# A gated attention and feed-forward kernel: the split of the weights moved between engines and made in place

## The diff under test

There are eight slots, four of them held through the attention. A remainder now overwrites the raw piece in its own memory, so the ring of raw buffers is gone and a piece is loaded into its slot once the slot's former piece is used up. GpSimd makes the remainders of pieces 0 to 3 in the last four periods of the attention; VectorE those of pieces 4 to 7, one at the end of each of the steps n = 0 to 3; for pieces 8 to 11 (down) ScalarE writes hi and then the negative, rounded, over the raw piece, and a DMA issued by GpSimd adds the raw piece from HBM to it.

```diff
-W_SLOTS = 6
-EARLY_SLOTS = 2
-VECTOR_LO = (2, 3)
+W_SLOTS = 8
+EARLY_SLOTS = 4
+ADDED_LO = (8, 9, 10, 11)
...
-        w_raw = keep("w_raw", [P, RAW_RING, PIECE])
+        with ExitStack() as start:
+
+            w_early_raw = start.enter_context(nc.sbuf_tensor("w_early_raw", [P, EARLY_SLOTS, PIECE], F32))
+        w_early_lo = keep("w_early_lo", [P, EARLY_SLOTS, PIECE], F32R)
         w_early_hi = keep("w_early_hi", [P, EARLY_SLOTS, PIECE], F32R)
...
             def load_w(q):
                 kind, j = ORDER[q]
-                if q >= RAW_RING:
-
-                    wait_lo(sp, q - RAW_RING)
-                sp.dma_start(w_raw[:, q % RAW_RING, :], (w_gate, w_up, w_down)[kind][j]
-                             ).then_inc(w_loaded[q % RAW_RING], 16)
+                wait_slot(sp, q)
+                sp.dma_start(w_raw(q), (w_gate, w_up, w_down)[kind][j]).then_inc(w_loaded[q % W_SLOTS], 16)
...
-            pool.wait_ge(xn_ready, QT * (G + 1))
-            for q in range(EARLY_SLOTS, PIECES):
-                if q not in VECTOR_LO:
-                    split_lo(q)
+            for i, q in enumerate(ADDED_LO):
+                kind, j = ORDER[q]
+                pool.wait_ge(w_neg_ready, 4 * i + 4)
+                pool.dma_start(w_slot(q)[1], (w_gate, w_up, w_down)[kind][j], accum_op=ALU.add).then_inc(w_lo_added[i], 16)
...
-                    act.wait_ge(w_loaded[q % RAW_RING], 16 * (q // RAW_RING + 1))
-                    wait_slot(act, q)
-                act.activation(hi[:, s], w_raw[:, q % RAW_RING, s], ACT.Copy).then_inc(w_hi_ready, 1)
+                    act.wait_ge(w_loaded[q % W_SLOTS], 16 * (q // W_SLOTS + 1))
+                act.activation(hi[:, s], w_raw(q)[:, s], ACT.Copy).then_inc(w_hi_ready, 1)
+                if q in ADDED_LO:
+
+                    act.activation(lo[:, s], w_raw(q)[:, s], ACT.Copy, scale=-1.0).then_inc(w_neg_ready, 1)
...
-            for q in range(EARLY_SLOTS, EARLY_SLOTS + 4):
-                for n in range(4):
-                    round_w(q, n)
-
...
                                ACT.Tanh, scale=0.5).then_inc(tanh_done, 1)
+                if EARLY_SLOTS + n < PIECES:
+                    for part in range(4):
+                        round_w(EARLY_SLOTS + n, part)
                 if d == 0 and j >= 1:
 
                     act.wait_ge(kept_ready, j)
                     act.activation(kept_hi[:, j - 1, :, :], kept[:, :, :], ACT.Copy).then_inc(kept_hi_ready, 1)
-                if EARLY_SLOTS + 4 + n < PIECES:
-                    for part in range(4):
-                        round_w(EARLY_SLOTS + 4 + n, part)
                 act.wait_ge(hid_ready, n + 1)
...
-            for q in VECTOR_LO:
-                vector_lo(q)
+            VECTOR_AT = {0: 4, 1: 5, 2: 6, 3: 7}
...
                 if d == 1:
                     keep_two(j)
+                if n in VECTOR_AT:
+                    vector_lo(VECTOR_AT[n])
             rest_kept(JB - 1)
```

More of the change, by code:

```diff
@@ L35 @@
 M_BANKS = 3
-RAW_RING = 4
 WARM_LOAD, WARM_Q, WARM_CHUNK, WARM_ROW, WARM_NORM = 14, 1, 1, 4, 18
@@ L155, in build @@
         warm = keep("warm", [P, 512], BF16)
-        w_raw = keep("w_raw", [P, RAW_RING, PIECE])
+        with ExitStack() as start:
+            w_early_raw = start.enter_context(nc.sbuf_tensor("w_early_raw", [P, EARLY_SLOTS, PIECE], F32))
+        w_early_lo = keep("w_early_lo", [P, EARLY_SLOTS, PIECE], F32R)
         w_early_hi = keep("w_early_hi", [P, EARLY_SLOTS, PIECE], F32R)
-        w_early_lo = keep("w_early_lo", [P, EARLY_SLOTS, PIECE], F32R)
         k_stack = att_sb("k_stack", [3 * HD + 1, SLOTS, SKP], F32R)
@@ L182, in build @@
         attention.close()
+        with ExitStack() as start:
+            w_late_raw = start.enter_context(nc.sbuf_tensor("w_late_raw", [P, W_SLOTS - EARLY_SLOTS, PIECE], F32))
+        w_late_lo = ffn_sb("w_late_lo", [P, W_SLOTS - EARLY_SLOTS, PIECE], F32R)
         w_late_hi = ffn_sb("w_late_hi", [P, W_SLOTS - EARLY_SLOTS, PIECE], F32R)
-        w_late_lo = ffn_sb("w_late_lo", [P, W_SLOTS - EARLY_SLOTS, PIECE], F32R)
         xT_hi = ffn_sb("xT_hi", [P, G, SQ], F32R)
@@ L196, in build, with w_raw @@
         kept_lo = ffn_sb("kept_lo", [P, JB, M, SQ], F32R)
+        def w_raw(q):
+            i = q % W_SLOTS
+            return w_early_raw[:, i, :] if i < EARLY_SLOTS else w_late_raw[:, i - EARLY_SLOTS, :]
         def w_slot(q):
[L199 to L202, removed]
+            i = q % W_SLOTS
+            if i < EARLY_SLOTS:
+                return w_early_hi[:, i, :], w_early_lo[:, i, :]
+            return w_late_hi[:, i - EARLY_SLOTS, :], w_late_lo[:, i - EARLY_SLOTS, :]
         ps_max = [es.enter_context(nc.psum_tensor(f"ps_max{i}", [P, 512], F32)) for i in range(M_BANKS)]
@@ L225, in build @@
         v_loaded = [sem(f"v_loaded{i}") for i in range(2)]
-        w_loaded = [sem(f"w_loaded{i}") for i in range(RAW_RING)]
+        w_loaded = [sem(f"w_loaded{i}") for i in range(W_SLOTS)]
         k3_loaded = [[sem(f"k3_loaded{i}{hh}") for hh in range(2)] for i in range(2)]
@@ L257, in build @@
         w_hi_ready = sem("w_hi_ready")
-        w_lo_ready = sem("w_lo_ready")
+        w_lo_pool = sem("w_lo_pool")
         w_lo_vector = sem("w_lo_vector")
+        w_neg_ready = sem("w_neg_ready")
+        w_lo_added = [sem(f"w_lo_added{q}") for q in ADDED_LO]
         xt_turned = sem("xt_turned")
@@ L288, in wait_lo @@
         def wait_lo(eng, q):
-            if q in VECTOR_LO:
-                eng.wait_ge(w_lo_vector, 4 * VECTOR_LO.index(q) + 4)
+            if q < EARLY_SLOTS:
+                eng.wait_ge(w_lo_pool, 4 * q + 4)
+            elif q in ADDED_LO:
+                eng.wait_ge(w_lo_added[q - ADDED_LO[0]], 16)
             else:
-                eng.wait_ge(w_lo_ready, 4 * (q - sum(v < q for v in VECTOR_LO)) + 4)
+                eng.wait_ge(w_lo_vector, 4 * (q - EARLY_SLOTS) + 4)
         def score_bank(u, kt):
@@ L410, in _ @@
                 if later(g) == 0:
-                    for q in range(RAW_RING):
+                    for q in range(EARLY_SLOTS):
                         load_w(q)
-            for q in range(RAW_RING, PIECES):
+            for q in range(EARLY_SLOTS, PIECES):
                 load_w(q)
@@ L428, in split_lo @@
                     pool.wait_ge(w_hi_ready, 4 * q + n + 1)
-                    pool.tensor_tensor(lo[:, s], w_raw[:, q % RAW_RING, s], hi[:, s].bitcast(F32), ALU.subtract
-                                       ).then_inc(w_lo_ready, 1)
+                    pool.tensor_tensor(lo[:, s], w_raw(q)[:, s], hi[:, s].bitcast(F32), ALU.subtract
+                                       ).then_inc(w_lo_pool, 1)
             def rest_k(g, half):
@@ L562, in round_w @@
             def round_w(q, n):
-                hi, _lo = w_slot(q)
+                hi, lo = w_slot(q)
                 s = slice(W_PART * n, W_PART * n + W_PART)
                 if n == 0:
-                    act.wait_ge(w_loaded[q % RAW_RING], 16 * (q // RAW_RING + 1))
-                    wait_slot(act, q)
-                act.activation(hi[:, s], w_raw[:, q % RAW_RING, s], ACT.Copy).then_inc(w_hi_ready, 1)
+                    act.wait_ge(w_loaded[q % W_SLOTS], 16 * (q // W_SLOTS + 1))
+                act.activation(hi[:, s], w_raw(q)[:, s], ACT.Copy).then_inc(w_hi_ready, 1)
+                if q in ADDED_LO:
+                    act.activation(lo[:, s], w_raw(q)[:, s], ACT.Copy, scale=-1.0).then_inc(w_neg_ready, 1)
             for i in range(ORDER_Q[0]):
@@ L768, in vector_lo @@
                     dve.wait_ge(w_hi_ready, 4 * q + n + 1)
-                    dve.tensor_tensor(lo[:, s], w_raw[:, q % RAW_RING, s], hi[:, s].bitcast(F32), ALU.subtract
+                    dve.tensor_tensor(lo[:, s], w_raw(q)[:, s], hi[:, s].bitcast(F32), ALU.subtract
                                       ).then_inc(w_lo_vector, 1)
-            for q in VECTOR_LO:
-                vector_lo(q)
+            VECTOR_AT = {0: 4, 1: 5, 2: 6, 3: 7}
             def keep_two(j):
```

## What the kernel has to compute

```python
x = x + jnp.tanh(g_xattn[0]) * _mha(_layernorm(x), ctx_2048, ctx_2048)     # 16 heads, masked
h = _layernorm(x)
h = jax.nn.silu(h @ w_gate) * (h @ w_up)          # 512 -> 2048
# of each four neighbours in the last dimension the two of largest magnitude stay
h_sparse = _sparsify_2to4(h)
x = x + jnp.tanh(g_ffn[0]) * (h_sparse @ w_down)  # 2048 -> 512
```

## Baseline

| what | value |
|---|---|
| time, median of 3 runs | 237.75 us (235.25 to 238.95) |
| time of the profiled execution | 236.5 us |
| its span, slowest core | 234.5 us (cores 226.0 to 234.5) |
| busy: PE, DVE, ACT, POOL | 88%, 65%, 49%, 44% |
| last score read by the attention, about | 137.7 us |
| PE's wait for ScalarE's transposed tokens, ending at 147.6 us | 2.5 us |
| POOL subtracts of weight pieces after the attention, start and time of eight | 145.18: 11.77; 162.98: 11.39; 179.54: 12.08; 196.45: 12.10 us |
| VectorE, remainder of what is kept, 128x1024, from SBUF | 1.23 us |
| mean granted clock of TensorE, cores | 0.942 to 0.970 |

### Profiler output for the unedited kernel

How to read it: one execution, slowest core, us unless ns; L and a number is a source line. 1 busy time by engine, 2 the same in 40 slices (tenths; PEclk the granted TensorE clock), 3 DMA queues, 4 the chain that set the end, 5 groups by cost and what they waited for, 6 DMA issues and landing times.

```text
span 234.5 us, 3757 instructions; the slowest of 8 cores (226.0 to 234.5 us)
## 1 busy us (share of the span) xinstructions
PE 206.1 (88%) x1389; PEld 148.7 (63%) x1389; DVE 153.3 (65%) x342; ACT 115.4 (49%) x228; POOL 102.2 (44%) x76
## 2 busy tenths in 40 slices
PE   6269799999999999799999996899945986999985
PEld 2144456566656566465656552899945976998865
DVE  2779983786656686347663227693597796797832
ACT  2264495959448564245576979313706507403110
POOL 9199594676001400000053532972973964950000
PEclk9958999999999999859999999799995897999999
DMA  6889797800997999940002331009974000000002
GB/s 146 211 233 333 162 243 156 272 12 0 188 219 204 297 325 255 239 139 0 0 3 56 126 113 67 0 13 307 367 229 163 1 0 3 0 0 3 0 0 89
DMA packets 7178, 30.34 MB, mean 129 GB/s; under 512 B 1388, under 2 KB 2796, under 8 KB 5624
## 3 DMA queue, kind: packets, MB, share of 16 engines
q1 hardware_dynamic: 6584, 29.58, 44.3%
q10 hardware_dynamic: 576, 0.53, 1.0%
HBM read 23.45 MB, written 0.52 MB: 102 GB/s over the span
## 4 chain that ended last, share of the span: by engine, by line
PE 41%; DVE 30%; DMA 12%; ACT 10%; issue 4%; POOL 1%; SPq 1%; ACTq 0%
PE ps_o L932 15%; PE ps_max L885 10%; PE ps_s L910 8%; DMA k_stack<-kT_lo 6%; ACT w_late_hi L568 4%; DVE w_late_lo L769 4%; DMA w_raw<-w_up 3%; DMA x_sb<-x 3%; DVE beats L779 2%; DVE beats L778 2%; DVE kept L797 2%; DVE beats L780 2%; DVE wins L783 2%; PE ps_o L1055 2%; DVE max_part L674 2%
## 5 line engine op out<-in xcount | busy, mean ns | idle before, releaser
L590 ACT ACTIVATE probs<-ps_s 128x512 f32<-128x512 f32 (+4 forms) x98 | 48.3, 531 | 36.5 <-PE ps_s L910 20.1
L674 DVE TENSOR_REDUCE max_part<-ps_max 128x1 f32<-128x512 f32 (+1 forms) x80 | 49.2, 646 | 24.3 <-PE ps_max L885 23.7
L932 PE MATMUL ps_o<-probs,v_ones 128*33 128x256 f32 (+4 forms) x416 | 50.0, 360 | 0.0
L885 PE MATMUL ps_max<-k_stack,q_stack 96*128 96x512 f32 (+2 forms) x112 | 46.5, 450 | 4.0 <-DVE q_stack L655 1.9
L429 POOL TENSOR_TENSOR w_early_lo<-w_raw,w_early_hi 128x512 fp32r<-128x512 f32 x16 | 21.6, 1366 | 54.9 <-ACT w_early_hi L568 54.9
L429 POOL TENSOR_TENSOR w_late_lo<-w_raw,w_late_hi 128x512 fp32r<-128x512 f32 x24 | 35.9, 1532 | 17.5 <-ACT w_late_hi L568 17.5
L325 POOL TENSOR_TENSOR k_stack<-k_raw,k_stack 32x512 fp32r<-32x512 f32 (+4 forms) x25 | 31.5, 1284 | 13.6 <-ACT k_stack L544 13.4
L910 PE MATMUL ps_s<-q_stack,k_stack 97*128 97x256 f32 (+1 forms) x196 | 33.8, 291 | 0.1
L885 PEld LDWEIGHTS ps_max<-k_stack,q_stack 96*128 96x128 f32 x112 | 21.5, 203 | 18.5 <-issue 6.0
L932 PEld LDWEIGHTS ps_o<-probs,v_ones 128*33 128x33 f32 (+1 forms) x416 | 19.8, 111 | 19.8 <-issue 5.9
L910 PEld LDWEIGHTS ps_s<-q_stack,k_stack 97*128 97x128 f32 (+1 forms) x196 | 28.7, 191 | 3.4 <-ACT probs L590 1.4
(11 more groups left out here) (125 smaller groups left out, 382.5 us busy)
## 6 DMA issues: line engine op xcount, KB each, us to landing
k_raw<-k SPq DMA_DIRECT2D x8, 600.8 KB, 9.4
w_raw<-w_gate SPq DMA_DIRECT2D x4, 1024.0 KB, 8.7
w_raw<-w_up SPq DMA_DIRECT2D x4, 1024.0 KB, 9.7
w_raw<-w_down SPq DMA_DIRECT2D x4, 1024.0 KB, 8.5
v_ones<-v SPq DMA_DIRECT2D x4, 858.0 KB, 17.5
k_stack<-kT_hi SPq DMA_DIRECT2D x16, 200.2 KB, 8.7
kT_raw<-kT SPq DMA_DIRECT2D x2, 801.0 KB, 7.9
k_stack<-kT_lo SPq DMA_DIRECT2D x8, 200.2 KB, 9.0
```

The lines of the kernel that those rows point to most:

```text
L590: act.activation(probs[0:K, e % P_RING, :, q0:SQ], score_bank(u, kt)[0:K, :].rearrange("p (h q) -> p h q", h=2)[:, :, q0:SQ], ACT.Exp, sca ...
L674: dve.tensor_reduce(part, bank[:, 0:w], AX.X, ALU.max).then_inc(max_read, 1)
L885: pe.matmul(bank[:, 0:w], q_stack[0:3 * HD, 2 * u + hh, P * t:P * t + P], k_stack[0:3 * HD, slot(2 * u + hh), a:a + w], start=True, stop=T ...
L932: last = pe.matmul(ps_o[u % 2][64 * hh:64 * hh + VW, q0:SQ], v_ones[0:K, g % 2, kt, 2 * (u % 2) + hh, 0:VW], probs[0:K, e % P_RING, hh, q0 ...
```

## Measured

The kernel now needs 5.8% less time.

The changed kernel takes 223.26 us (median of 4 runs, 221.43 to 227.42) where the kernel before takes 238.35 us (235.25 to 241.57) on the same chip: ratio 0.9415, 95% interval 0.9247 to 0.9582. Its profiled execution took 223.81 us, with a span of 221.8 us on the slowest core (cores 213.1 to 221.8); before, 236.5 and 234.5 us.

The account below looks back on a forecast made before the run. VectorE was taken to set the feed-forward stage's pace. Terms -13.5 + 1 - 2.5 - 4 + 5 + 3 + 2 = -9, and about 2 us more from packing, gave -11 us: 237.75 to 226.5 us, range 220 to 234.

Parts of the forecast that it names:

- Three selections of two of four: Feed-forward stage, VectorE: with GpSimd's subtracts gone, three picks of the two largest of four lose about 4.5 us each, -13.5 us.
- VectorE's subtracts double: Feed-forward stage: VectorE's own weight subtracts grow from 8 to 16, 9.48 us before, 10.4 us estimated after, +1 us.
- The start: Start of the feed-forward stage: -2.5 us, -4 us and about -2 us from earlier tokens, earlier weights and tighter work.
- the transposed tokens: Stage start: ScalarE no longer rounds sixteen parts (8.43 us) ahead of them, so TensorE's wait goes, -2.5 us.
- the reloaded piece: ScalarE's 7.29 us wait goes as the second block's weights are ready from the attention; half lies behind VectorE, -4 us.
- better packing: Near the stage's start, ScalarE's and VectorE's work fits together better, about -2 us.
- ScalarE's doubled copies: Last two blocks: down-weight copies take 4.4 us instead of 2.2 ahead of the selection's magnitudes, +2 to 3 us each, +5.
- TensorE's floor: Feed-forward blocks: with VectorE faster, TensorE's 11.5 us of products per block sets a lower limit, +3 us.
- The last adding DMA: Down weights: at up to about 17 us, the first three come in time and the last ends about 2 us late, +2.
- The rival: Adding DMAs run one after another at 11 us or more, last down weight some 10 us late, 236 us; no separate chance.

## Looking back

### Why the prediction was right

The prediction was 226.5 us in a range of 220 to 234; 223.26 us was measured. The main cause of the 15 us is the one that it named first: GpSimd no longer subtracts beside VectorE in the feed-forward stage. With these subtracts left out of the kernel before, it takes 225.89 against 239.05 us, and its feed-forward stage 75.1 against 89.4 us. With idle subtracts on GpSimd, which nobody reads, put into the changed kernel, it takes 239.31 us. With the early weights and the eight slots kept but all remainders given back to GpSimd, the kernel takes 239.99 us.

**Three selections of two of four lose 4.5 us each, 13.5 us.** Right. They went from 9.4, 10.1 and 10.1 us to 5.55 us each, 12.9 us.

**VectorE's subtracts double, +1 us.** Right in kind, a little high: sixteen parts take 9.96 us (4 x 2.49), the eight before took 9.48 us. Twice the work costs half a microsecond because each part fell from 1.19 to 0.62 us.

**The start: -2.5 us for the transposed tokens, -4 us for the reloaded piece, -2 us for better packing.** The right way, 8.5 us in all and too low. TensorE's wait of 2.5 us is gone. From the normalizing row to the first `kept` row the stage is 14.0 us shorter; 3.8 of these belong to the first selection, 10.2 us to the rest. With GpSimd's subtracts alone left out of the kernel before, this stretch is already 8.2 us shorter (25.5 us on core 4 instead of 33.7): VectorE's eight subtracts ahead of the first step fell from 9.48 to 4.89 us. The reason given for the reloaded piece, that the second block's weights are ready from the attention, missed. The piece that ScalarE waited 7.29 us for holds gate weights of the fourth block. Its load was issued at 155.82 us, once VectorE had made the remainder that held its buffer. In the changed kernel this load is issued at 140.47 us, into a slot that is already free.

**ScalarE's doubled copies, +5 us.** Right mechanism, wrong size. VectorE does wait 3.27 us for the magnitudes in each of the last two blocks, where it waited 1.20 and 0.70 us before, 4.6 us more. But with the copies taken out the stage gets only 2.0 us shorter, 73.0 instead of 75.0 us: most of VectorE's longer wait falls where TensorE still has products to do.

**TensorE's floor, +3 us.** Right in kind, and more important than its place in the sum. It was put down from 11.5 us of gate and up products per block; the changed kernel has 11.7. TensorE's waits behind VectorE's silu fell from 9.1 to 1.9 us. With GpSimd's subtracts alone left out of the kernel before, VectorE's blocks take 12.4 us, in the changed kernel 14.7, 16.2 and 14.4 us, yet both stages end after 75 us. TensorE is busy for 71.6 us in the one and 70.3 us in the other, and waits 2.8 and 4.0 us: in the changed kernel the wait of 2.5 us at the start is gone, and waits of 1.9 and 1.8 us for VectorE stand in its place. So the early weights are no second cause that adds to the first. Together with the adding DMAs they are the means by which GpSimd's subtracts leave the stage; the kernel with these left out simply lacks that work. Of the 14.4 us of the stage, 14.3 came with GpSimd's subtracts left out alone; the 2.6 us between the medians of these two kernels are less than the 5 to 6 us by which the runs of either spread.

**TensorE's clock, not in the sum.** Of the 14.4 us, 5.6 us are TensorE's same products at a granted clock of 1.00 instead of 0.92, and 8.8 us are waits that are gone. The prediction counted VectorE's time and left the clock out.

**The last adding DMA 2 us late.** Mis-sized. An adding DMA of a 1 MB piece landed in 8.5 us (7.9 to 9.4), not in up to 17; a plain load of the same piece took 5.0 us in the changed kernel. The last weight came at 213.25 us, when TensorE's first load of it began, 0.1 us behind the last remainder of the kept values (213.14 us). On this core the price is 0.1 us instead of 2. On core 6 the last weight came 0.6 us behind the kept values.

The rival, adding DMAs of 11 us or more in a row, did not come about, but the tie of 0.1 us shows how little room there was. When GpSimd was given six idle subtracts ahead of the second adding DMA, TensorE waited 3.1 us for a down weight.

That the sum came within 3.2 us is in part luck. It adds terms of engines that work side by side: the start was forecast too low, the copies (+5, measured 2.0) and the last adding DMA (+2, measured 0.1) too dear, and once TensorE is the floor such terms no longer add up.

### What to carry to other kernels

Before giving GpSimd work to relieve VectorE, look at VectorE's rows while GpSimd runs: if one shape has two durations, and the long one is near that of a GpSimd instruction, the relief can cost more than it saves. Here VectorE was faster with 8 more subtracts of its own than with GpSimd's help. Small instructions suffer most, so put GpSimd's work beside VectorE rows that read PSUM, as the attention's maxima do here. When the pacing engine is to be freed, work out the next engine's floor first: three different kernels of this study end the stage in 73.0 to 75.1 us at a granted clock of 0.98 or more, with TensorE waiting 4.0 us of it at most. And look at TensorE's granted clock behind its long waits: a wait that goes away can give back more than its own length.

### What the runs showed of the hardware

VectorE and GpSimd took turns by whole instructions: six idle subtracts of GpSimd, 9.14 us, stretched six instructions of a selection, and the seventh had its lone length again. VectorE's 128x256 sum of f16 comparisons took 0.28 us alone and 1.38 us beside GpSimd, five times as long, its 128x768 comparison of f32 magnitudes 0.96 and up to 1.66 us; a fp32 subtract of two SBUF operands 0.62 and 1.19 us. An instruction with one operand in PSUM did not change (0.69 us).

The Trainium skill states the rule behind this in "SBUF — State Buffer", section "Who interferes with whom": a VectorE instruction with two SBUF inputs contends with a GpSimd instruction that reads SBUF, by an exclusive lock on the ports that they share, and one with at most one SBUF input does not contend outside the two-port modes. The trace agrees on both: rows of 0.28 us alone start 1.30 to 1.33 us apart beside subtracts that take 1.28 us alone, and silu and hid keep their 0.69 us.

GpSimd pays less: its subtract took 1.28 us in the attention, where VectorE's maxima read PSUM, and 1.51 us beside the selections.

TensorE's granted clock fell behind long waits: to 0.50 for 4.35 us behind the wait of 6.01 us. The stage's 502 matmuls took 75.9 us at a mean clock of 0.92 in the kernel before, and 70.3 us at 1.00 in the changed kernel, whose longest wait there was 1.9 us. With idle subtracts on GpSimd, where TensorE waited up to 7.4 us, they took 76.5 us at 0.91.

An adding DMA moved 1 MB in 8.5 us; while only such DMAs ran, from 196 to 204 us in the changed kernel, the DMA engines were busy for 0.99 of the time at 197 GB/s, where plain loads in the kernel before ran at 322 GB/s and a share of 0.98 (160 to 168 us). In the Trainium skill, "Collectives: The Full Stack", section "The bandwidth ceiling: the fold count and why AG ≠ RS ≠ AR", a ring step whose DMA adds (ReduceScatter) reaches about half the bandwidth of one that copies, because the add reads two sources. The ratio here, for loads from HBM into SBUF, is 0.61, a smaller loss.
